# Reciprocal deviations by logarithm, exponential and a Newton step instead of GpSimd's power, in two stages of a two-layer tower

**Profiler page.** One profiled execution on the slowest core, in us unless ns is written; L12 is line 12 of the kernel. 1 busy time (PEld: TensorE's weight loads), 2 busy tenths in 40 slices (PEclk: granted clock), 3 DMA queues, 4 the chain that ended last, 5 costly groups with the idle time before them and its releaser, 6 DMA issues. The chain is left out here.

```text
span 2052.1 us, 47209 instructions
## 1 busy us (share of the span) xinstructions
PE 1704.3 (83%) x14383; PEld 1487.0 (72%) x14383; DVE 1117.6 (54%) x3547; ACT 875.4 (43%) x1800; POOL 790.7 (39%) x840
## 2 busy tenths in 40 slices
PE   5888419999999999999999597888866409999990
PEld 3555319999999999999999364555655408888880
DVE  2788816666656665666565693776577701222214
ACT  2655314444444444444444384555411104444440
POOL 6888741111111111111111352333278744554550
PEclk9989759999999999999999798998866559999995
DMA  5333231221222222222221474222111027666647
GB/s 131 111 104 101 67 91 47 54 59 47 54 55 50 58 52 49 61 49 49 61 49 34 130 277 150 84 85 83 29 41 39 16 67 217 182 173 164 167 124 252
DMA packets 227940, 190.61 MB, mean 93 GB/s; under 512 B 27428, under 2 KB 197447, under 8 KB 225779
## 3 DMA queue, kind: packets, MB, share of 16 engines
q1 hardware_dynamic: 198880, 147.16, 26.6%
q0 software_dynamic: 20224, 32.04, 5.1%
q10 hardware_dynamic: 8594, 8.40, 1.2%
HBM read 112.60 MB, written 85.24 MB: 96 GB/s over the span
## 5 line engine op out<-in xcount | busy, mean ns | idle before, releaser
L1048 POOL DMA_INDIRECT YT<-e_y_t,e_place x152 | 148.5, 977 | 698.2 <-DVE e_y_t L1175 681.5
L1065 PE MATMUL ps<-e_xT,e_w1s 128*128 128x128 f32 x2432 | 323.1, 276 | 0.4 <-ACT e_xT L1124 0.4
L1071 PE MATMUL ps<-e_xT,e_w3s 128*128 128x128 f32 x2432 | 322.2, 276 | 0.0
L1087 PE MATMUL ps<-w,e_g_t 128*128 x2432 | 321.3, 275 | 0.0
L1117 ACT ACTIVATE e_gate_t<-ps 128x512 f32<-128x512 f32 x304 | 181.5, 597 | 285.0 <-PE ps L1065 285.0
L1065 PEld LDWEIGHTS ps<-e_xT,e_w1s 128*128 128x128 f32 x2432 | 297.7, 193 | 0.6 <-ACT e_xT L1124 0.6
L1071 PEld LDWEIGHTS ps<-e_xT,e_w3s 128*128 128x128 f32 x2432 | 297.0, 193 | 0.0
L1087 PEld LDWEIGHTS ps<-w,e_g_t 128*128 128x128 f32 x2432 | 295.7, 192 | 0.2 <-issue 0.2
L1161 DVE TENSOR_TENSOR e_g_t<-e_gate_t,ps 128x512 f32<-128x512 f32 x304 | 209.2, 688 | 105.6 <-PE ps L1071 103.6
L2147 POOL DMA_INDIRECT YT<-i_y_t,i_place x160 | 155.4, 971 | 177.9 <-DVE i_y_t L2205 87.4
L1143 DVE COPY e_w3s<-w 128x512 f32 x304 | 130.1, 428 | 165.8 <-issue 165.1
(11 more groups left out here) (275 smaller groups left out, 2659.5 us busy)
## 6 DMA issues: line engine op xcount, KB each, us to landing
i_w<-in_L_ffn_W SPq DMA_DIRECT2D x64, 512.0 KB
f_bd<-BD SPq DMA_DIRECT2D x128, 128.0 KB, 2.7
BD<-d_pos SPq DMA_DIRECT2D x15, 1024.0 KB, 4.9
XS<-filler SPq DMA_DIRECT2D x38, 325.0 KB, 4.5
w<-in_L_ffn_W SPq DMA_DIRECT2D x48, 256.0 KB
e_x<-XS SPq DMA_DIRECT2D x152, 70.0 KB
YT<-filler SPq DMA_DIRECT2D x38, 256.0 KB, 4.4
i_x<-XS SPq DMA_DIRECT2D x64, 130.0 KB
```

The lines of the kernel that those rows point to most:

```text
L1048: nc.gpsimd.indirect_dma_start(out=YT0, out_offset=bass.IndirectOffsetOnAxis(ap=place[:, n % RING:n % RING + 1], axis=0), in_=y[:, n % RIN ...
L1065: last = nc.tensor.matmul(p1[p][:, bass.ts(c, P)], w1s[:, p, bass.ts(c, P)], xT[:, m % 2, :], start=True, stop=True)
L1071: last = nc.tensor.matmul(p3[p][:, bass.ts(c, P)], w3s[:, p, bass.ts(c, P)], xT[:, m % 2, :], start=True, stop=True)
L1087: last = nc.tensor.matmul(py[p][:, 0:D], g[:, p, c, :], w2[:, bass.ds(e, 1), c, :].rearrange("p o d -> p (o d)"), start=(c == 0), stop=(c ...
```

**Starting point.**

| what | value |
|---|---|
| median of three runs | 2054.99 us |
| profiled execution | 2053.76 us (span 2052.1 us) |
| TensorE, VectorE, ScalarE, GpSimd busy | 83%, 54%, 43%, 39% |
| GpSimd busy, 100 to 150 us (layer 0's routing) | 40.78 of 50 us |
| VectorE busy there | 41.00 of 50 us |
| GpSimd busy, 1540 to 1560 us (projection) | 15.65 of 20 us |
| VectorE busy there | 15.46 of 20 us |

**Computes.**

```python
def _layernorm(x, axis=-1, eps=1e-05):
    m = jnp.mean(x, axis=axis, keepdims=True)
    v = jnp.var(x, axis=axis, keepdims=True)
    return (x - m) / jnp.sqrt(v + eps)

h = take(L0_tok_w, x)                          # (64, 128) tokens
h = h + L0_attn(_layernorm(h))                 # softmax over the queries, masked
h = h + L0_ffn(_layernorm(h))                  # 16 experts, top 2 groups, top 2 in each
h = h + L1_attn(_layernorm(h))                 # 8 heads
h = h + L1_ffn(_layernorm(h))                  # 64 experts, 2 hash buckets per token
```

**Patch.** In both stages the power leaves GpSimd. ScalarE takes the logarithm of variance plus epsilon and then the exponential of -0.5 times it, as a guess g. VectorE makes one Newton step of it, g (1.5 - 0.5 (v + eps) g g), in three operations, each waiting for the one before, and no longer adds epsilon in an operation of its own. In `layer0_attention` one call serves both normalisations, that of quad n + 1 and the second one of quad n - 3, in 19 rounds, after keys in ScalarE's list and ahead of the shifts in VectorE's. In `layer1_project` it is one call a quad, 16 in all. Blank lines and the hunks with buffer and semaphore names are left out.

```diff
@@ -325,15 +325,19 @@
             return ctx.enter_context(nc.sbuf_tensor(name, shape, dt))
         filler0 = sb("filler0", [P, ROW0])
         causal = sb("causal", [P, P])
-        power = sb("power", [P, QUAD])
+        eps = sb("eps", [P, 1])
         warm = sb("warm", [P, 1])
         xidx = sb("xidx", [P, TILES], I32)
         wq, wk, wv = sb("wq", [P, D]), sb("wk", [P, D]), sb("wv", [P, D])
         bq, bk, bv = sb("bq", [P, 1]), sb("bk", [P, 1]), sb("bv", [P, D])
         wr = sb("wr", [P, GROUPS, EPG0])
         br = sb("br", [P, GROUPS, EPG0])
-        st, mv = sb("st", [P, QUAD, 6]), sb("mv", [P, 4, QUAD, 2])
-        ve, rstd = sb("ve", [P, 4, QUAD]), sb("rstd", [P, 4, QUAD])
+        st, moments = sb("st", [P, QUAD, 6]), sb("moments", [P, 4, 2, QUAD, 2])
+        logs, guess = sb("logs", [P, 2, QUAD]), sb("guess", [P, 2, 2, QUAD])
+        near, off = sb("near", [P, 2, QUAD]), sb("off", [P, 2, QUAD])
+        rstds = sb("rstds", [P, 4, 2, QUAD])
+        mv, mv1 = moments[:, :, 0], moments[:, :, 1]
+        rstd, rstd1 = rstds[:, :, 0], rstds[:, :, 1]
         xn = sb("xn", [P, 3, QUAD, D])
         xT = sb("xT", [P, 2, QUAD * P])
         qT = sb("qT", [P, 2, QUAD * P])
...
@@ -454,18 +461,6 @@
                     nc.gpsimd.indirect_dma_start(
                         out=H[:, i, :], out_offset=None, in_=A["L0_tok_w"],
                         in_offset=bass.IndirectOffsetOnAxis(ap=xidx[:, i:i + 1], axis=0)).then_inc(got[n % 8], 16)
-            def deviation(n):
-                pool.wait_ge(s["a_ve"], done(n))
-                reuse(pool, s["a_xn"], n, 4)
-                nc.gpsimd.tensor_tensor(rstd[:, n % 4, :], ve[:, n % 4, :], power[:], ALU.pow).then_inc(s["a_rstd"], 1)
-            def deviation1(n):
-                pool.wait_ge(s["a_ve1"], done(n))
-                reuse(pool, s["a_xn1"], n, 4)
-                nc.gpsimd.tensor_tensor(rstd1[:, n % 4, :], ve1[:, n % 4, :], power[:], ALU.pow).then_inc(s["a_rstd1"], 1)
             def scatter(n, part):
...
@@ -529,12 +524,8 @@
             more = {0: (2, 3), 1: (4,), 2: (5,), 3: (6, 7), 4: (8, 9), 5: (10, 11), 6: (12, 13), 7: (14,), 8: (15,)}
             for n in range(0, N + 8):
-                if n < N:
-                    deviation(n)
                 if 0 <= n - 8:
                     scatter(n - 8, range(0, QUAD // 2))
-                if 0 <= n - 3 < N:
-                    deviation1(n - 3)
                 for m in more.get(n, ()):
                     fetch(m)
                 if n == 1:
...
@@ -551,6 +542,23 @@
             nc.scalar.activation(warm[:], filler0[:, 0:1], ACT.Exp)
+            def sets(n):
+                return slice(0 if n + 1 < N else 1, 2 if n - 3 >= 0 else 1)
+            def deviations(n):
+                both = sets(n)
+                if n + 1 < N:
+                    act.wait_ge(s["a_mv"], done(n + 1))
+                if n - 3 >= 0:
+                    act.wait_ge(s["a_mv1"], done(n - 3))
+                nc.scalar.activation(logs[:, both], moments[:, (n + 1) % 4, both, :, 1], ACT.Ln,
+                                     bias=eps[:, 0:1]).then_inc(s["a_logs"], 1)
+                act.wait_ge(s["a_logs"], made_at(n))
+                reuse(act, s["a_off"], n + 1, 2)
+                nc.scalar.activation(guess[:, n % 2, both], logs[:, both], ACT.Exp, scale=-0.5).then_inc(s["a_guess"], 1)
             def probabilities(n):
                 p = n % 2
...
@@ -631,6 +639,8 @@
                     values(n - 2)
                 if 0 <= n - 1 < N:
                     keys(n - 1)
+                if n < N + 3:
+                    deviations(n)
                 if 0 <= n - 2 < N:
                     residual(n - 2)
                 if 0 <= n - 4 < N:
...
@@ -655,12 +665,25 @@
                     last = V.bn_stats(st[:, j, :], H[:, n * QUAD + j, :])
                 last.then_inc(s["a_st"], 1)
                 dve.wait_ge(s["a_st"], done(n))
+                reuse(dve, s["a_xn"], n, 4)
                 for j in range(QUAD):
                     last = V.bn_aggr(mv[:, n % 4, j, :], st[:, j, :])
                 last.then_inc(s["a_mv"], 1)
-                dve.wait_ge(s["a_mv"], done(n))
-                reuse(dve, s["a_rstd"], n, 4)
-                V.tensor_scalar_add(ve[:, n % 4, :], mv[:, n % 4, :, 1], EPS).then_inc(s["a_ve"], 1)
+            def deviations(n):
+                both = slice(0 if n + 1 < N else 1, 2 if n - 3 >= 0 else 1)
+                p, r = n % 2, (n + 1) % 4
+                dve.wait_ge(s["a_guess"], made_at(n))
+                V.scalar_tensor_tensor(near[:, both], moments[:, r, both, :, 1], EPS, guess[:, p, both], ALU.add,
+                                       ALU.mult).then_inc(s["a_near"], 1)
+                dve.wait_ge(s["a_near"], made_at(n))
+                V.scalar_tensor_tensor(off[:, both], near[:, both], -0.5, guess[:, p, both], ALU.mult,
+                                       ALU.mult).then_inc(s["a_off"], 1)
+                dve.wait_ge(s["a_off"], made_at(n))
+                reuse(dve, s["a_xn1"], n - 3, 4)
+                V.scalar_tensor_tensor(rstds[:, r, both], off[:, both], 1.5, guess[:, p, both], ALU.add,
+                                       ALU.mult).then_inc(s["a_rstd"], 1)
             def normalised(n):
...
@@ -694,16 +717,14 @@
                     last = V.bn_stats(st1[:, j, :], H[:, n * QUAD + j, :])
                 last.then_inc(s["a_st1"], 1)
                 dve.wait_ge(s["a_st1"], done(n))
+                reuse(dve, s["a_shift1"], n, 4)
                 for j in range(QUAD):
                     last = V.bn_aggr(mv1[:, n % 4, j, :], st1[:, j, :])
                 last.then_inc(s["a_mv1"], 1)
-                dve.wait_ge(s["a_mv1"], done(n))
-                reuse(dve, s["a_rstd1"], n, 4)
-                V.tensor_scalar_add(ve1[:, n % 4, :], mv1[:, n % 4, :, 1], EPS).then_inc(s["a_ve1"], 1)
             def shifts1(n):
-                dve.wait_ge(s["a_rstd1"], done(n))
+                dve.wait_ge(s["a_rstd"], made_at(n + 3))
                 reuse(dve, s["a_xn1"], n, 4)
                 V.scalar_tensor_tensor(shift1[:, n % 4, :], mv1[:, n % 4, :, 0], -1.0, rstd1[:, n % 4, :], ALU.mult,
                                        ALU.mult).then_inc(s["a_shift1"], 1)
...
@@ -1863,20 +1889,13 @@
         @blk.gpsimd
         def _(pool):
-            nc.gpsimd.memset(power[:], -0.5).then_inc(s["g_const"], 1)
+            nc.gpsimd.memset(eps[:], EPS).then_inc(s["g_const"], 1)
             nc.gpsimd.memset(carry[:], 0.0)
             nc.gpsimd.iota(dest[:], pattern=[[P * PICKS1, QUAD], [1, PICKS1]], base=0, channel_multiplier=PICKS1,
                            allow_small_or_imprecise_dtypes=True)
             nc.gpsimd.iota(expert[:], pattern=[[1, E1]], base=0, channel_multiplier=0,
                            allow_small_or_imprecise_dtypes=True)
             nc.gpsimd.memset(rows[:, :, :, :, D:D + 1], 0.0).then_inc(s["h_const"], 1)
-            pool.wait_ge(s["g_const"], 1)
-            def deviation(n):
-                pool.wait_ge(s["g_ve"], done(n))
-                reuse(pool, s["g_xn"], n, DEEP)
-                nc.gpsimd.tensor_tensor(rstd[:, n % DEEP, :], ve[:, n % DEEP, :], power[:], ALU.pow).then_inc(s["g_rstd"], 1)
             def scatter(n):
...
@@ -1889,16 +1908,24 @@
                             in_=rows[:, n % RING, i, k, :], in_offset=None, bounds_check=SLOTS1 - 1,
                             oob_is_err=False).then_inc(sent[n % RING], 16)
-            for n in range(-3, QUADS):
-                if n + 3 < QUADS:
-                    deviation(n + 3)
-                if 0 <= n:
-                    scatter(n)
+            for n in range(QUADS):
+                scatter(n)
             for n in range(QUADS - RING, QUADS):
                 pool.wait_ge(sent[n % RING], 16 * QUAD * PICKS1 * (n // RING + 1))
         @blk.scalar
         def _(act):
+            act.wait_ge(s["g_const"], 1)
+            nc.scalar.activation(warm[:], ident[:, 0:1], ACT.Exp)
+            def deviation(n):
+                act.wait_ge(s["g_mv"], done(n))
+                nc.scalar.activation(logs[:], mv[:, n % DEEP, :, 1], ACT.Ln, bias=eps[:, 0:1]).then_inc(s["g_logs"], 1)
+                act.wait_ge(s["g_logs"], done(n))
+                reuse(act, s["g_rstd"], n, 2)
+                nc.scalar.activation(guess[:, n % 2], logs[:], ACT.Exp, scale=-0.5).then_inc(s["g_guess"], 1)
             def added(n):
...
@@ -1924,6 +1951,8 @@
                     added(n + 5)
                 if 0 <= n + 2 < QUADS:
                     twin(n + 2)
+                if 0 <= n + 4 < QUADS:
+                    deviation(n + 4)
         @blk.vector
         def _(dve):
...
@@ -1937,12 +1966,20 @@
                     last = V.bn_stats(st[:, n % 2, j, :], H[:, n * QUAD + j, :])
                 last.then_inc(s["g_st"], 1)
                 dve.wait_ge(s["g_st"], done(n))
+                reuse(dve, s["g_xn"], n, DEEP)
                 for j in range(QUAD):
```

(35 more changed lines are left out.)

**Predicted.** GpSimd, with its row stores and the powers between them, was taken as the bound where the change acts. 2055 less 13 us (projection) and 16 us (routing) gave 2026 us, between 2012 and 2042.

**After the run.** The kernel now needs 0.72% more time.

The change makes the kernel slower: median 2072.14 us of 14 runs against 2057.93 us, a ratio of 1.0072 with a 95% interval of 1.0044 to 1.01. The forecast was 2026 us. The profiled execution took 2072.24 us (span 2070.5 us), against 2053.76 us (span 2052.1 us).

A forecast was written before the change was run, and what follows sets the result against it.

The forecast's parts named there:

- the unlikely case: Routing loop: logarithm and exponential share no loaded table, two reloads for each of 19 rounds, about 2075 us; slower 0.07.
- That logarithm and exponential share a loaded table: ScalarE, both stages: the forecast of 2026 us counted no table reloads between logarithm and exponential.
- What a reload costs: ScalarE in the routing loop: an assumed 1 to 2 us for each of two reloads in each of 19 rounds.
- Routing, 16 us of gain: Layer 0's routing: 11 us from an earlier end, some 10 us from a shorter loop, about 5 us given back.
- the stage's end at the last slots plus 21 us of stores: Routing: last slots, about 3 us of weights and 21 us of stores end it at 279 us against 290.
- the loop shorter by 10 us: Routing: the loop, freed of GpSimd's pace, may run some 10 us shorter.
- the new work's price of 5 us: Routing: VectorE's wait for ScalarE's guess and three more dependent operations give back about 5 us.
- the distance of the eight sets of slots: Routing: slots come every 23.3 us against 21 us of stores, so GpSimd without powers overtakes them.
- Projection, 13 us of gain: Projection: 16 powers leave GpSimd, three before the first store; the other 13 save 1.05 us each, 14 us, counted as 13.

**Why the prediction was wrong.**

The kernel became slower because ScalarE loads a function table ahead of every logarithm and every exponential: 72 loads, which cost 21.6 us of the kernel's time. Without them the same change makes the kernel 0.7% faster. The prediction missed the direction, and this main cause stood in it as the unlikely case: with two table reloads a round the kernel would take about 2075 us, and "slower" got 7%. That 2075 lies near the measured 2072.14 us is luck. It puts some 49 us of loads on top of 2026 us, while the loads cost 21.6 us, and the kernel without them took 2048.79 us and not 2026.

- **That logarithm and exponential share a loaded table: failed, and this step decides the outcome.** ScalarE loaded a table of 1283 ns ahead of each of the 36 logarithms and 36 exponentials, 92.4 us in all. With one table holding both functions loaded once at the start of each of the two stages, and nothing else altered, the kernel took 2048.79 us against 2061.08 before on the same chip, ratio 0.9932 (0.9907 to 0.9958), where the changed kernel has 1.0072 (1.0044 to 1.01). In the traces that is 21.6 us: 18.3 in the routing and 3.6 in the projection, with a few tenths the other way elsewhere. The Trainium skill (the page "ScalarE: Activation LUTs", section "Table sets: the hidden batching unit") states that one set, `natural_log_exp_and_others`, has both functions and that a logarithm followed by an exponential needs one load. Such a set works, as that run shows. But the trace of the changed kernel has two loads a pair, so here the trace doesn't agree with one load: the loads that were placed automatically did not keep one set for both functions. Which sets they were, the trace doesn't show.
- **What a reload costs: the assumed 1 to 2 us held for one load, 1283 ns, but not for the sum.** The trace of the kernel before has that duration too, in the one load at the start of a stage. Charged in full, as the prediction did, the 40 loads of the routing would be 51.3 us; they moved its end by 18.3 us. Of these, 12.5 us are there at the first slots already, which came at 108.45 us against 95.91 with one table. The other 33 us of loads went into time in which ScalarE had no work: up to the first expert matmul that fell from 177.9 to 144.4 us. VectorE, which works its list in order, waits 45.9 us for the guess instead of 18.7, and 25.8 us for the softmax's exponentials instead of 23.4. With the loads placed behind the exponential instead, so that the guess doesn't wait for them, the routing still ended at 319.2 us, against 323.2 us with the loads ahead of the two functions and 304.9 us with none. So most of the cost remains when the guess is out of the loads' way, and their place ahead of the guess is worth 4.0 us. With the guess out of the way VectorE waits 33.0 us for the softmax's exponentials, 9.6 us more than with one table. Two loads in each of 19 rounds of the kernel before, where VectorE doesn't wait for a guess, cost the routing 5.4 us in the trace of a run of 2054.68 us; four of that kernel's six runs took about 2072 us, and none of them was traced.
- **Routing, 16 us of gain: failed even without the loads.** With one table the first expert matmul came at 304.9 us against 300.1, 4.8 us later. Three terms were wrong: the stage's end at the last slots plus 21 us of stores (11 us of gain), the loop shorter by 10 us once it is free of GpSimd's pace, and the new work's price of 5 us.

For the first, the forecast averaged the distance of the eight sets of slots, 23.3 us. The sets of the kernel before show that the average hides two regimes (timeline of VectorE, start us, us):

```profile
91.66 0.18 DVE L813 CAST r_slot<-r_slot_f 128x16 int32<-128x16 f32 x1
117.70 0.18 DVE L813 CAST r_slot<-r_slot_f 128x16 int32<-128x16 f32 x1
145.46 0.20 DVE L813 CAST r_slot<-r_slot_f 128x16 int32<-128x16 f32 x1
171.65 0.17 DVE L813 CAST r_slot<-r_slot_f 128x16 int32<-128x16 f32 x1
197.56 0.25 DVE L813 CAST r_slot<-r_slot_f 128x16 int32<-128x16 f32 x1
221.91 0.23 DVE L813 CAST r_slot<-r_slot_f 128x16 int32<-128x16 f32 x1
239.86 0.17 DVE L813 CAST r_slot<-r_slot_f 128x16 int32<-128x16 f32 x1
254.55 0.17 DVE L813 CAST r_slot<-r_slot_f 128x16 int32<-128x16 f32 x1
```

The sets come 24 to 28 us apart up to the sixth, 26.1 us on average, slower than GpSimd's stores even with the powers between them (16 x 1.285 + 4 x 1.08 = 24.9 us), and 18 and 15 us apart at the end, faster than the bare 20.6 us of stores (a store takes 1.285 us with its issue, and a power pushes the next one back by 1.08 us). That GpSimd's stores never waited for slots does not contradict this: fetches and powers ahead of it in GpSimd's list had kept the first one back to 101.1 us, 9.4 us behind its slots, and some of that was still left at the end. So the last three sets of stores queue behind the sixth set of slots: 221.9 + 3 (weights) + 61.7 = 287 us, and the kernel before started its last store at 289.0 us. About 2 us were left to gain there. With all 32 powers taken away and nothing put on ScalarE, the last store began at 284.1 and the first expert matmul came at 295.2 us, 4.9 us earlier than before and not 11. The same rule gives that store's time: the sixth set of slots came at 219.6 us, and 219.6 + 3 + 61.7 = 284.3 us.

For the second, with the powers gone the eight sets of slots came at 90.5 to 252.1 us instead of 91.7 to 254.6, so the loop was shorter by 1.3 us and not by 10: GpSimd had not set its pace.

For the third, the new work of ScalarE and VectorE had been put at about 5 us. It cost 9.7 us in the routing without any table load in the rounds: 304.9 us against those 295.2 us. The first slots came at 95.9 us against 90.5 and the sixth at 229.2 against 219.6.

- **Projection, 13 us of gain: right in its mechanism, with a miscount.** GpSimd is the bound there: its stores wait for slots once, ahead of the first. Powers and stores of the kernel before, then the stores after:

```profile
1491.69 1.01 POOL L1879 TENSOR_TENSOR g_rstd<-g_ve,g_power 128x4 f32<-128x4 f32 x1 [7.27 <-DVE g_ve L1945]
1494.98 1.06 POOL L1887 DMA_INDIRECT XS<-g_rows,h_slot  x1 [2.28 <-DVEq L2008]
L1887 POOL DMA_INDIRECT XS<-g_rows,h_slot x128: 971/972/1204, 1495.0 to 1672.0; - x128
```

```profile
L1906 POOL DMA_INDIRECT XS<-g_rows,h_slot x128: 969/972/1070, 1525.8 to 1689.0; - x128
```

From the first to the last store it took 163.2 us instead of 177.0, 13.8 us less. The power at 1491.69 us is the fourth, so four of the 16 stand ahead of the first store and not three, and the 12 others make 12.7 us. The stores themselves also became shorter, 975 ns on average instead of 998, with some 2 us more of issue between them. So that 13 powers fit the 13.8 us is in part luck. The stage took 209.9 us instead of 218.6, because its first store now stands 27.6 us behind the stage's first matmul instead of 22.4. With one table that distance is 23.4 us and the stage took 206.3 us, 12.3 less than before. The changed projection alone, with the routing of the kernel before, ran at 0.9941 (0.9905 to 0.9977). ScalarE waits for other engines in this stage (with one table it is busy 35.0 of 206.3 us), and its 41 us of loads cost some 3.5 us, all of it ahead of the first store: the stores take 163.2 us with the loads and 163.7 without.

Not settled: why two loads a round cost 14.3 us in the routing with logarithm, exponential and Newton step, and 5.4 us in the traced run of the kernel before. From 100 to 200 us the granted clock was 0.86 and 0.85 where the loads stand beside the new work (the loads behind the guess, the changed kernel), against 0.88 to 0.90 in the kernel before, with its powers taken away, with the loads put into it, and with one table; and the queries' matmul had a median of 1057 and 1061 ns instead of 697 ns. Up to the first expert matmul TensorE was busy for 195.9 and 197.8 us with the loads beside the new work, and for 185.1 us with one table, for some 909 matmuls in each; with the loads in the kernel before it was 189.5 us, without them 183.5. So the matmuls' own time, as the profile has it, grew by 10.8 and 12.8 us over that with one table. Whether the lower clock is part of the cause or follows from the longer waits was not tried.

**What to carry to other kernels.**

Before an exponential is paired with a logarithm in a loop, count the table loads that the compiled program will have: here they cost about 22 us, and one load by hand of a set with both functions at the start of each stage turned a loss of 0.7% into a gain of 0.7%. An engine that shows no waits has not thereby been shown to set the pace: compare its own period (24.9 us here) with that of its suppliers (26 us), in the steady part and in the tail apart, since an average over both (23.3 us) names the wrong bound. Free an engine of work where it is the bound for a whole stage, as in the projection, and not where it bounds only the drain.

**What the runs showed of the hardware.**

A switch of the table cost the 1283 ns of the load and nothing visible beside it: the load began at 197.16 us and the logarithm behind it at 198.46 us, 1.30 us later. The Trainium skill (the page "ScalarE: Activation LUTs", section "What ACT_TABLE_LOAD costs") gives 1283 ns for the load, which every row here agrees with, and some 1380 ns of drain on top, which the rows of this kernel don't show; the measurement decides here. Copies, the adding of a bias and the exponential ran from the set that also holds the logarithm with no further load and at the same speed: in the routing a copy of 512 columns took 586 ns on average against 585 in the kernel before, the keys' 704 against 700, and the softmax's exponential of 128 columns 369 against 368.

The loads put into the kernel before gave two groups of times 18 us apart from one and the same program, with granted clocks of 0.904 and 0.894 to 0.896; the kernel before shows the same spread on one chip, 2050.71 to 2069.94 us. So differences of some 10 us were read here from stages of the traces, and the medians only for the sign.
